# Block 0's projections placed between the steps of block 1's first feed-forward network

**Profile.** The page is one execution under the profiler, slowest core; times in us unless marked ns, Lnnn a source line. Parts: engine busy times, 40 slices in busy tenths (PEclk is TensorE's granted clock), DMA queues, the critical chain, the costliest instruction groups (busy, mean ns, idle before and its releaser), DMA issues.

```text
span 900.5 us, 30800 instructions
## 1 busy us (share of the span) xinstructions
PE 844.4 (94%) x12744; PEld 811.9 (90%) x12744; DVE 622.3 (69%) x1502; ACT 359.0 (40%) x716; POOL 249.6 (28%) x234
## 2 busy tenths in 40 slices
PE   3958899999899999999899999999999989999998
PEld 3958889999899998999799998899989979899998
DVE  6546795685857777576777868668585898697642
ACT  5453262434425353343523436244452462234421
POOL 2022343130442133221223224313044133612100
PEclk9989999999999999999999999999999999999999
DMA  9214535102434023402324302621043145510000
GB/s 249 84 35 119 158 98 161 54 26 61 116 116 109 13 64 100 131 27 65 85 77 134 96 24 70 176 80 53 9 116 114 42 126 134 158 47 2 1 25 24
DMA packets 66313, 76.04 MB, mean 84 GB/s; under 512 B 12702, under 2 KB 48670, under 8 KB 66176
## 3 DMA queue, kind: packets, MB, share of 16 engines
q1 hardware_dynamic: 66176, 74.09, 29.5%
HBM read 56.75 MB, written 17.30 MB: 82 GB/s over the span
## 4 chain that ended last, share of the span: by engine, by line
PE 77%; issue 6%; DVE 6%; SPq 4%; ACT 2%; POOL 2%; DMA 2%; ACTq 0%; POOLq 0%; DVEq 0%
PE bank L1092 22%; PE bank L1094 20%; PE bank L1093 20%; PE bank L1127 3%; SPq L437 3%; PE bank L1250 2%; PE bank L1310 2%; PE bank L1289 1%; PE bank L1329 1%; PE bank L1264 1%; PE bank L1344 1%; DMA parts_scratch<-pc 1%; DMA dm<-f_scratch 1%; PE bank L1270 1%; POOL pc L555 1%
## 5 line engine op out<-in xcount | busy, mean ns | idle before, releaser
L643 ACT ACTIVATE r_h<-bank 128x512 fp32r<-128x512 f32 x128 | 76.5, 598 | 232.1 <-PE bank L1127 175.3
L1092 PE MATMUL bank<-xT_hi,wi_hi 128*128 128x256 f32 x512 | 146.6, 286 | 1.7 <-DVE r_l L835 1.2
L1092 PE MATMUL bank<-wo_hi,r_h 128*128 128x256 f32 x512 | 146.2, 286 | 0.2
L1094 PE MATMUL bank<-xT_lo,wi_hi 128*128 128x256 f32 x512 | 143.7, 281 | 0.0
L1094 PE MATMUL bank<-wo_lo,r_h 128*128 128x256 f32 x512 | 143.7, 281 | 0.0
L1093 PE MATMUL bank<-wo_hi,r_l 128*128 128x256 f32 x512 | 143.7, 281 | 0.0
L1093 PE MATMUL bank<-xT_hi,wi_lo 128*128 128x256 f32 x512 | 143.5, 280 | 0.0
L835 DVE SCALAR_TENSOR_TENSOR r_l<-bank,r_h 128x512 fp32r<-128x512 f32 x128 | 87.6, 685 | 75.9 <-ACT r_h L643 75.7
L1092 PE MATMUL bank<-xT_hi,wgu_hi 128*128 128x256 f32 x352 | 101.7, 289 | 0.0
L1092 PEld LDWEIGHTS bank<-xT_hi,wi_hi 128*128 128x128 f32 x512 | 96.8, 189 | 3.6 <-DVE vq L915 1.7
L1094 PE MATMUL bank<-xT_lo,wgu_hi 128*128 128x256 f32 x352 | 98.3, 279 | 0.0
(11 more groups left out here) (157 smaller groups left out, 2114.2 us busy)
## 6 DMA issues: line engine op xcount, KB each, us to landing
dm<-f_scratch SPq DMA_DIRECT2D x128, 128.0 KB, 2.9
arena<-parts_scratch SPq DMA_DIRECT2D x96, 128.0 KB
arena<-parts_scratch SPq DMA_DIRECT2D x96, 64.0 KB
arena<-parts_scratch SPq DMA_DIRECT2D x32, 192.0 KB
x<-in_x SPq DMA_DIRECT2D x16, 256.0 KB, 3.1
parts_scratch<-pa SPq DMA_DIRECT2D x64, 64.0 KB
parts_scratch<-pb SPq DMA_DIRECT2D x64, 64.0 KB
parts_scratch<-pc SPq DMA_DIRECT2D x64, 64.0 KB
```

The lines of the kernel that those rows point to most:

```text
L643: nc.scalar.activation(flat(r_h[:, n]), U[use % 2][:], ACT.Relu).then_inc(f_rh, 1)
L1092: nc.tensor.matmul(dst, lh, rh, start=first, stop=False, **more)
L1094: return nc.tensor.matmul(dst, lh, rl, start=False, stop=last, **more)
```

**Starting point.**

| what | value |
|---|---|
| median of 3 timed runs | 903.35 us (903.12 to 905.36) |
| profiled execution, span | 900.5 us |
| TensorE busy | 844.4 us, 94% |
| VectorE busy | 622.3 us, 69% |
| ScalarE busy | 359.0 us, 40% |
| GpSimd busy | 249.6 us, 28% |
| mean granted TensorE clock | 0.992 |

**Reference program.**

```python
x = x + 0.5 * ffn(layernorm(x))        # "1": first FFN
z = layernorm(x)
h = rmsnorm(z) * ln1_w                 # "A": projections and gates
q, k, v = h @ wq, h @ wk, h @ wv       # 16 heads of 16
i_gate, f_gate = exp(clip(h @ wi + bi, -10, 10)), sigmoid(h @ wf + bf)
# for each row in time: C = f*C + i*outer(v, k);  n = f*n + i*k
#                       y = C q / max(|n.q|, 1)
z2 = z + y @ wo
h2 = rmsnorm(z2) * ln2_w               # "L": gated MLP
x = x + z2 + (silu(h2 @ w_gate) * (h2 @ w_up)) @ w_down
x = x + 0.5 * ffn(layernorm(x))        # "2": second FFN, same weights as the first
# ffn(x): the expert of 8 is chosen by argmax(x @ gate_W.T + gate_b);
#   relu(x @ wi_W.T + wi_b + rank-4 term of that expert) @ wo_W.T + wo_b, width 1024
```

**Patch.** The runs "1" of block 1 and "A" of block 0 change places in the list of runs, and a new list of dense steps, DENSE, mixes them: four steps of the FFN, four of the projections (k and gates), then FFN steps alternating with q, q and the first transposed k, and after the eighth FFN step the four that are left (transposed k, forget gates, v, v). So each step has its own place in the count of uses of the banks, r.at, where r.use held the start of a run. The copy into xT waits for the end of the run two places back. The first sixth of the order strings is new on each engine that has one, up to "2V G 3U G U 2V 2S" on TensorE, and what follows is the same. The first steps of block 0's first FFN are in the order they had. The functions that read the banks on ScalarE and VectorE are restated step by step in the same way as the one shown for TensorE, with the same instructions.

```diff
@@ -55,7 +55,7 @@
 AX_X = mybir.AxisListType.X
 
 
-RUNS = [("1", 0), ("A", 0), ("1", 1), ("A", 1), ("1", 2)]
+RUNS = [("1", 0), ("1", 1), ("A", 0), ("A", 1), ("1", 2)]
 for _b in range(BLOCKS):
     RUNS += ([("L", _b)] + ([("1", _b + 3)] if _b < BLOCKS - 3 else []) + ([("A", _b + 2)] if _b < BLOCKS - 2 else [])
              + ([("2", _b)] if _b < BLOCKS - 2 else []))
@@ -66,6 +66,22 @@
 USES = {"1": FT, "2": FT, "L": 2 * IT, "A": A_V + 2}
 PAIRS = {"1": FT // 2, "2": FT // 2, "L": IT // 2, "A": 0}
 PARTS = 4
+STEPS = {"1": FT, "2": FT, "L": IT, "A": A_V + 2}
+
+
+MIXED = "1111AAAA1A1A1A1AAAA"
+
+
+def in_order():
+
+    of = {i: iter(range(STEPS[kind])) for i, (kind, _) in enumerate(RUNS)}
+    for i in of:
+        if i == 1:
+            for kind in MIXED:
+                mixed = 1 if kind == "1" else 2
+                yield mixed, next(of[mixed])
+        for n in of[i]:
+            yield i, n
 
 
 class Run:
@@ -80,55 +96,65 @@
         self.l = sum(kind == "L" for kind in before)
         self.a = sum(kind == "A" for kind in before)
         self.d = self.k + self.l
-        self.use = sum(USES[kind] for kind in before)
+        self.at = []
         self.slot = sum(2 * PAIRS[kind] for kind in before)
         self.pairs = PAIRS[self.kind]
 
 
+    def end(self):
+
+        return self.at[-1] + USES[self.kind] // STEPS[self.kind]
+
+
 RUN = [Run(i) for i in range(len(RUNS))]
+DENSE = list(in_order())
+_uses = 0
+for _i, _n in DENSE:
+    RUN[_i].at.append(_uses)
+    _uses += USES[RUN[_i].kind] // STEPS[RUN[_i].kind]
 FFN_RUN = [r for r in RUN if r.ffn]
 OF = {(r.kind, r.b): r for r in RUN}
 
 ORDER = {
     "PE": """
-        3G U G 5U 2V 4U 2V 4U 2V 2U 2V 2G 5U G U 2G 2U G 8U V U V 3U 2V 2U 2S Y U V 3U V U 2V 2M S M Y S Y G Y S M G 5U 2M U S Y U M G Y U S Y S M G M U M Y G
-        2U G Y 4U Y 3U 2V 2M 3U V Y V U Y 2U 2V G 3U G U 2V 2S 3U V U G U V U V G 3U Y G 2S 2U V G 3M 2V 4U Y V 4U V U V U V G 3U G V 3U 2V U V U Y 3U Y 2M S
...
+        3G U G 5U V 2U V G 2U 2V 4U G V 2U V G 2V G 6U V 2U G 2V G V 10U V 3U V 3U V U V 2U G 2S G 2U M Y M 2U S U M S U Y U G M Y M Y S M U S Y G Y U 2M Y U
+        M G Y U 2S G Y 4U M Y 2U M 2U V M V U Y U 2V 2U Y U 2V G 3U G U 2V 2S 3U V U G U V U V G 3U Y G 2S 2U V G 3M 2V 4U Y V 4U V U V U V G 3U G V 3U 2V U V
+        U Y 3U Y 2M S U M G U S Y S 2M Y G Y 2U S M G 2U G 3U Y 2U V U Y V Y 4U 2S 3M V Y V U Y 3U V U V U G 2V 2U G 2U V U S Y S 2M U V U V G 3U G 2U M G V U
...
     "DVE": """
-        H 4G 2H G H 2G 4H G R 6H 2R 2H R 2H 3R H G 3R 6G R 2G R G R H 3R G 2R 2G 3R G 2R 2H R 4H 2R 2D 3R G 2P D 2R D Y R Y D R 2G Y P G Y P Y G Y D G R G R G
...
+        H 4G 2H G H 2G 3H 2G 2H R 2H R H 3G H 4R H G 2H R 2H G H 2R G R 3G R 2G 2R G R H G 7R 2H R 2H R H R H 3R G 3R 2G R G R D G R D 2P G R G R Y G Y R D R
+        G Y R G R D 2P Y D 3Y G R P R Y D Y R P Y R Y R Y G D Y G Y 2R 3G P D Y R P R D Y G D Y R Y D 2R Y R Y 2G R G 2R 4G 6R G 4R G 2R P R P G 3R G R Y 2R G
...
@@ -1094,16 +1126,17 @@
                 return nc.tensor.matmul(dst, lh, rl, start=False, stop=last, **more)
 
             def U_():
-                for r in RUN:
+                for i, s in DENSE:
+                    r = RUN[i]
                     n = r.i % 2
                     if r.ffn:
 
-                        begun = [(s, part) for s in range(2 * r.pairs) for part in range(2)]
-                        if r.k == 0:
-                            begun[1], begun[2] = begun[2], begun[1]
+                        begun = [(s, 0), (s, 1)]
+                        if r.k == 0 and s < 2:
+                            begun = [] if s else [(0, 0), (1, 0), (0, 1), (1, 1)]
...
-                            use = r.use + s
+                            use = r.at[s]
...
                     elif r.kind == "A":
-                        yield from projections(r, n)
+                        projection(r, n, s)
+                        yield
...
@@ -738,7 +766,7 @@
                         act.wait_ge(g_tr, 2 * r.i + h + 1)
                         if r.i > 1:
-                            act.wait_ge(f_up, RUN[r.i - 1].use)
+                            act.wait_ge(f_up, RUN[r.i - 2].end())
                         nc.scalar.copy(xT_h[:, r.i % 2, h].rearrange("p c t -> p (c t)"), G[:]).then_inc(g_hi, 1)
...
```

More of the change, by code:

```diff
@@ L98 @@
[L98 to L101, removed]
@@ new lines @@
+        2U Y 2V 3M U Y V 2U Y 3U V U G U 2V U V U G 2U S 2U 2V U 2S Y V G 3U G 2U S G 3M V U G 2V 2U Y U V U V 2U G 3U 2V G 4U V U V 2U 2V Y 2U Y 2U 3M U S Y
+        G U 2S Y G M Y U 2M S G M Y 2U G 3U Y 3U V 2U 2S M Y 2V M 3U Y V Y 4U V G V 2U G 2V U S 3U V 2U V S 2M Y U V G 3U G 2U S M G V U G 2V U Y 2U V 2U V U
+        G 2U 2V 3U G V 4U V U 2V U Y 3U M Y U G 2M U S M S 2Y G Y M 2U S G M U G 5U Y 2U V Y 2U Y V 2S 3M 2V Y 2U Y 2U V 2U G V 3U 2V G 3U V 2U 2M 2S Y U 2V
+        2U G 3U 2V G V U M 2U Y 2U Y U M Y S U M G M S U Y G Y 2S U Y 2M G U M G U Y 2U Y 3U M S Y M V M 3U V Y U Y 2V 2S Y 3U 3M U V U Y U Y V U G 2S Y M 2V
@@ new lines @@
+    "ACT": """
+        H 3G H 3G H 2G 7H G H R 2H R H 2G R 3H R G 2H 3G 2R H 2G 2R H G H 2R G R 2G 2H 2G R G R 2H 3R Z 5R A H 3R A 2R A 3R Z A R 5G R G 5R 2G Z G Y 2G A 3R G
+        R A Y Z R G R G R A Y R G A 5R Y R 5G R G 5R 3G R 3G 2R 2G 4R G 3R 2Z 2G 2R G Y R 2G R G 2R G 3R G R G 2R G A Z 4R G A G Y R A 2G 3R G Z 2R Y 2R A R Y
+        R 3G 2R 2G 3R G 3R 2G R 4G 2Z 2R 2G 3R G R Y 3R 5G 3R G 4R 3G 4R A 3R 3G Y A 2G 4R G 2A R Z Y 2R Y Z 2R 5G 6R G 4R 2G 2R 4G 2R 2G R G 3R 3G Z 2G 2R G
+        Z 3R Y 3G 2R Z 5R A G 3R Y A 4G 3R A G 2R Y Z 3R Y 2R 4G A R G 3R G 5R 6G 2R 2G 3R G 2R Y 2G R 3G 2R Z R G 4R Z R 4G 5R A 2R Y 2G A R 2G A 3R G Y A R
+        Z 3R Y Z 2R 4G R G R G 6R 3G R 2Z 3G 2R 2G 3R G 3R 5G R Y R G 4R 2G R Z 2R Z 4R A R G R 3G A Y R A 2G 2R A G 3R Y 2R Y 2R 5G 3R G 6R Z 2G 2R 3G 3R G Z
+        3R Y 4R G A 3R 2G A 3G Y R 2G A 2R 2Z G Y 2R A 2R Y 3R 4G Y Z R Z R G Y 2R G Z 4R Y 2R Z Y 4R 5G R G 5R 4G R 2G 2R 2G 3R G 2R G R 5G R 2G 3R G 9R""",
@@ L359, in a_use @@
         def a_use(b, n):
-            return OF["A", b].use + n
+            return OF["A", b].at[n]
         def values(b, j):
@@ L632, in R_ @@
             def R_():
-                for r in RUN:
+                for i, s in DENSE:
+                    r = RUN[i]
                     if r.kind == "A":
-                        yield from projections(r)
-                    for s in range(2 * r.pairs):
-                        slot, n = r.slot + s, (r.slot + s) % 2
+                        yield from projection(r, s)
+                    else:
+                        slot, n, use = r.slot + s, (r.slot + s) % 2, r.at[s]
                         if r.ffn:
-                            use = r.use + s
                             act.wait_ge(f_up, use + 1)
@@ L659, in R_, with projection @@
                             yield
-            def projections(r):
+            def projection(r, part):
                 b = r.b
                 own = b % 2
-                bank = lambda n: U[(r.use + n) % 2]
-                for j in range(TILES):
-                    act.wait_ge(f_up, r.use + A_K + j + 1)
+                bank, done = U[r.at[part] % 2], r.at[part] + 1
+                if part < A_Q:
+                    act.wait_ge(f_up, done)
                     if b > 1:
@@ L670, in projections @@
                         act.wait_ge(w_lo, weights_done("lora"))
-                    nc.scalar.copy(k32[:, own, j], bank(A_K + j)[:, 0:D]).then_inc(a_k32, 1)
+                    nc.scalar.copy(k32[:, own, part], bank[:, 0:D]).then_inc(a_k32, 1)
                     yield
-                for x in range(PARTS):
-                    y, of = PARTS * b + x, bank(part_bank(x))
-                    act.wait_ge(f_up, r.use + part_bank(x) + 1)
+                elif part < A_F:
+                    x = part - A_Q
+                    y = PARTS * b + x
+                    act.wait_ge(f_up, done)
                     if x < 2:
@@ L697, in projections @@
                         yield
[L698 to L706, removed]
+                elif part == A_F:
+                    act.wait_ge(f_up, done)
+                    if b:
+                        act.wait_ge(d_f, 16 * TILES * b)
+                    halves = lambda t: t.rearrange("p (m t) -> p m t", m=2)[:, :, 1:TH]
+                    nc.scalar.copy(halves(fTz[:]), halves(bank[:, 0:P])).then_inc(a_fTs, 1)
+                    yield
+                    input_gates(b, 1)
+                    yield
             def input_gates(b, h):
@@ L750, in G_ @@
                             of = FFN_RUN[r.k - 1]
-                            act.wait_ge(f_up, of.use + USES[of.kind])
+                            act.wait_ge(f_up, of.end())
                         else:
@@ L878, in projections @@
-            def projections(r):
+                    h, p = divmod(s, r.pairs)
+                    slot, n, use = r.slot + s, (r.slot + s) % 2, r.at[s]
+                    if r.ffn:
```

(170 more changed lines are left out.)

105 lines of the change are left out of this document (24 added, 81 removed).

**Effect.** Run time stayed within half a per cent, down by 0.39%.

| what | before | after |
|---|---|---|
| median of 22 timed runs each | 906.77 us | 903.16 us |
| ratio, 95% interval | | 0.9961 (0.9945 to 0.9976) |
| profiled execution, span | 900.5 us | 905.5 us |
| TensorE busy | 844.4 us | 847.8 us |
| mean granted TensorE clock | 0.992 | 0.987 |

The kernel became faster by 0.4%, 906.77 - 903.16 = 3.6 us, where 8 us were forecast. Single executions scatter by more than this: 902.32 to 913.29 us before, 898.80 to 907.66 us after. The profiled execution of before is one of its fastest and that of after its slowest, so their spans stand the wrong way round. What follows compares stretches of them, and a second trace of the changed kernel. Three executions of the kernel before, timed again later, fell into a slower state with 1174 to 2047 us and count in none of the ratios.

A forecast was written before the change was run, and what follows sets the result against it. TensorE was taken as the limit over most of the span, busy 707.70 of 730 us from 170 us on. The terms 10 + 2 - 4 = 8 us came off 903.35 us, giving about 895 us, range 886 to 903.

The forecast's parts named there:

- the first gap: TensorE's idle time between 40 and 80 us, 12.6 us, of which the new order was to remove 10 us.
- The price: At block 0's scan: dense work that stood inside it now stands ahead, so 4 us were to be given back.
- The prediction's own way to the other side: Block 0's scan starts later, TensorE waits 20 us instead of 5.1: about 906 us; slower by over 0.3%, chance 0.11.
- The clock: TensorE's clock, mean 0.87 from 40 to 80 us and low after the long wait: 2 us more gained.

**Why the forecast of 8 us was too high, though the side was right.**

**What the change did.** The kernel takes 903.16 us after and 906.77 us before, ratio 0.9961 (0.9945 to 0.9976); twelve more executions gave 903.38 us, ratio 0.9977 (0.9955 to 0.9999). The main cause of the small gain: TensorE's idle time was moved, and little of it removed. Between 40 and 80 us it fell from 12.6 us to 0.02 us. Between 80 and 140 us it rose from 5.1 us to 18.2 us in one trace of the changed kernel and 15.8 us in another. The dense work of block 1 that filled the first gap is the work that used to stand just ahead of block 0's scan and between its first steps. The scan itself began only 2 to 3 us earlier (at 93.2 us before, at 91.2 and 90.6 us after), and the stretch from there to block 1's scan took 74.5 and 72.5 us, not less than the 70.5 us of before, or 72.8 us in a trace of it in which block 0's scores read a constant tile.

**The first gap: right.** The prediction said that the preparation of block 1's feed-forward run between down-projections, eight half steps ahead of block 0's transposes, and feed-forward steps between projections would remove 10 of 12.6 us. They removed all of it. The steps between projections seem to count: with the eleven projections of block 0 in a row TensorE waited 10.6 us in them for freed banks, and the kernel took 917.31 us, though this edit also put the scan's first step later.

**The price: right in mechanism, too small by far. This is the step that failed.** The prediction had the scan of block 0 give back 4 us, since dense work that stood inside it now stands ahead of it. In idle time it gave back 18.2 - 5.1 = 13.1 us and 15.8 - 5.1 = 10.7 us. From the timed result, 12.6 - 3.6 = 9 us come back. The reasons it gave were VectorE, 88% busy there, and a load of dm of 3.73 us. But VectorE became less busy (29.65 us of 40 us where it had 35.01 us), and the longest waits were for queries and keys, 7.6 us in one trace and 5.3 us in the other. The prediction's own way to the other side, 20 us of waits in the scan and a time of 906 us, was nearer on the waits; but the scan did not start later, as that way had it, and the time still fell. The trace of before had the number needed. From 80 to 100 us TensorE was busy all the time with this dense work, and the step should have asked what else it could do there once the work was gone. In the list of dense steps the next is block 1's projections, which wait for their own preparation, and block 2's feed-forward run stands behind them. A part of the distance from the forecast of 895 us is no step of the sum: it started from the 903.35 us of three executions, and 22 of them gave 906.77 us.

**No single wait carries the price.** The longest, 5.5 us of a total of 7.6 us for queries and keys coming through DRAM, looked like the cause. With the loads of this scan step issued earlier it was gone, a wait of 6.5 us stood at block 1's transposes, and the time was 905.06 us (ratio 0.9996, 0.9971 to 1.0021). With block 0's scores read from a constant tile, so that no step of its scan waited for these loads, it was 904.10 us (0.9988, 0.9965 to 1.001). Extra matmuls of about 9 us, placed at the waits, delayed block 1's scan by 0.1 to 2.7 us in the changed kernel and by 4.3 to 8.2 us in the kernel before. So the changed kernel has slack on TensorE there that it can't use: with the additions the idle time from 80 to 140 us was 12.6 us instead of 18.2 and 15.8 us. The clock there also rose, to 0.97 from 0.86 and 0.89, and hid a part of the 9 us.

**The clock: open.** The prediction counted 2 us for a clock that would stay up. From 40 to 80 us it did: its mean was 0.87 before, which is 0.13 x 40 = 5.2 us short of full, and 1.00 after. It fell later instead: 0.83 over 20 us and 0.87 over 40 us, which is 3.4 + 5.2 = 8.6 us short, where it had been 1.00; in the second trace of the changed kernel it is 0.11 x 60 = 6.6 us. The Trainium skill, in "TensorE: Matmul & The Clock Gate", Part 1, says that the clock has two levels and that activity releases the lower one. In windows of 2 us this trace agrees, with 0.50 (1.2 GHz) behind a wait and 1.00 (2.4 GHz) once TensorE had been busy again. The columns are us, then busy time of TensorE, its weight load, VectorE, ScalarE and GpSimd, then the clock, the DMA share and GB/s:

```profile
94.00:96.00 2.00, 1.85 (x9) 1.88 (x10) 1.96 (x4) 0.00 (x0) 1.18 (x2) 0.50 0.16 56
...
98.00:100.00 2.00, 2.00 (x89) 1.96 (x83) 2.00 (x9) 0.45 (x2) 0.00 (x0) 1.00 1.06 202
```

So a gap that moves meets a low clock in its new place too. Whether it loses more than before is another matter, since the trace of the kernel before was a lucky one. Its mean clock of 0.992 is the top of what 43 other executions of that kernel show, 0.981 to 0.992. In its trace with the constant tile the clock was 0.79 from 40 to 80 us and 0.83 from 100 to 120 us, 8.4 + 3.4 = 11.8 us short. Over whole executions the median clock was 0.985 before (32 executions) and 0.989 after (12 beside those 32, and the same in 22 others). By an estimate from these medians the changed kernel is 0.004 x 903 = 3.6 us less short of full. How much of that is saved time no run shows.

**What stays open.** The chain that ended last goes through SyncE's issues, loads, VectorE, ScalarE and GpSimd in this stretch, and the edits above fit a pace that is set by such a chain; VectorE alone is not full in it (29.65 us of 40 us from 100 to 140 us, 35.01 us before). Which part of the scan or of block 1's projections would have to be shortened for a gain was not isolated. Nor does a trace show the net gain of 3.6 us as such: the start of block 1's scan varied by 2.6 us between two executions of the changed kernel, and by 3.9 us between the two traces of the kernel before, one of them with the constant tile. Moving block 2's feed-forward steps between block 1's projections, which would give TensorE work there, wasn't tried.

**What to carry to other kernels.**

Filling a gap with work taken from later pays only if the later stretch has something else to do, or gets shorter by itself: before counting a gap as gained, look at the stretch that the work comes from, and see what bounds it without that work. When a long chain (here projections, stores, loads, scan) starts hardly earlier and runs no faster, its end hardly moves, and removing the longest wait in it may only show the next one. Steps of a chain that waits for buffers are better not put in a row: that gave 10.6 us of waits here. And before a clock or a landmark is compared, take more than one execution: one trace of the kernel before had 0.992, and the median of its executions was 0.985.

**What the runs showed of the hardware that was not expected.**

**Added instructions cost far behind their place.** With 77 matmuls added ahead of 120 us, the part of the program behind block 1's first scores, with unchanged instructions, took 747.1 us in the changed kernel and 751.9 us in the kernel before. In all seven traces without added instructions it took 735.3 to 739.8 us. There the waits with no releaser in the profile grew: from 172 us on, in the kernel before without and with the additions, the waits of TensorE put to "issue" (total us, times, longest us) were

```profile
PE bank L1289 <- issue: 4.4, 3, 2.2
PE bank L1310 <- issue: 1.1, 1, 1.1
PE bank L1264 <- issue: 0.4, 1, 0.4
```

```profile
PE bank L1264 <- issue: 5.4, 4, 2.0
PE bank L1329 <- issue: 4.9, 3, 3.1
PE bank L1310 <- issue: 2.7, 2, 1.5
PE bank L1289 <- issue: 2.7, 2, 2.5
PE bank L1092 <- issue: 0.8, 1, 0.8
```

That is 5.9 us against 16.5 us, all but 0.8 us of it at lines with many small matmuls. The changed kernel with the additions has 16.4 us, and the seven traces without them have 5.5 to 6.9 us. One guess is that the loading of the instruction stream falls on other places once the stream is longer; no run isolated it. Kernels with added matmuls are better compared up to a landmark.

**SyncE's own time is not small.** It takes about 0.56 us for each store of the parts, so the 4 x 3 x 2 = 24 stores of one block take about 13 us of it, and eleven of them stand in the chain ahead of the scan. In the chain of the changed kernel, the landing of one store, and then the first and the last of ten issues without a gap, from 79.01 to 85.08 us:

```profile
73.93 2.20 DMA parts_scratch<-pc
...
79.01 0.58 SPq L463
...
84.51 0.57 SPq L463
```

The Trainium skill, in "DMA: Bandwidth & Descriptors", section "Issuing engines are not separate DMA queues", says that starting DMAs from several engines saves only the time to initiate them, usually small beside the DMA itself. Here a store of parts landed 2.20 us after the last issue, so 0.56 us is a quarter of it, and in the row of ten the issuing, 6.1 us, is the larger part. Whether a second issuing engine would help was not measured.
